# Second attention: scores from fp32 products of 32 rows in four row tiles instead of bf16 splits sent through DRAM

**Profile.** How to read it: one execution, slowest core, us unless ns; L and a number is a source line. 1 busy time by engine, 2 the same in 40 slices (tenths; PEclk the granted TensorE clock), 3 DMA queues, 4 the chain that set the end, 5 groups by cost and what they waited for, 6 DMA issues and landing times.

```text
span 190.9 us, 3474 instructions; the slowest of 8 cores (184.9 to 190.9 us)
## 1 busy us (share of the span) xinstructions
PE 131.4 (69%) x1112; PEld 81.7 (43%) x1112; DVE 105.2 (55%) x223; ACT 89.6 (47%) x172; POOL 52.7 (28%) x80
## 2 busy tenths in 40 slices
PE   6590000009859469898699339999985889999990
PEld 1450000003359125455465114434333479899990
DVE  1748999999502689872637606677512253121133
ACT  0478764423004794552154207797870284433423
POOL 4006676571859620820130301113100100000000
PEclk9967555555966799999999855999998899898889
DMA  7600000000854999500004251000000000000000
GB/s 142 180 0 2 0 2 0 0 0 3 170 52 49 258 299 332 190 3 0 0 5 112 77 154 57 5 2 0 3 0 3 0 0 0 0 3 0 3 0 27
DMA packets 12314, 10.19 MB, mean 53 GB/s; under 512 B 8785, under 2 KB 10841, under 8 KB 11721
## 3 DMA queue, kind: packets, MB, share of 16 engines
q1 hardware_dynamic: 12025, 9.59, 20.0%
q10 hardware_dynamic: 176, 0.19, 0.4%
q0 software_dynamic: 96, 0.20, 0.3%
HBM read 8.20 MB, written 0.98 MB: 48 GB/s over the span
## 4 chain that ended last, share of the span: by engine, by line
PE 40%; DVE 18%; ACT 14%; issue 11%; DMA 10%; SPq 2%; POOL 2%; DVEq 1%; ACTq 1%; POOLq 0%
PE ps L773 8%; PE ps L754 7%; PE ps L626 5%; PE ps L638 5%; PE ps L601 4%; DMA Kt<-states 3%; DMA Qs<-q_scratch 3%; DMA k_scratch<-Kt 2%; PE ps L486 2%; PE ps L523 2%; ACT probs L898 2%; DMA early_sb<-early 2%; DVE M L1106 2%; POOL M L396 2%; DVE ampT L1181 1%
## 5 line engine op out<-in xcount | busy, mean ns | idle before, releaser
L486 PE MATMUL ps<-idle 128*128 128x512 bf16 x124 | 34.7, 439 | 32.7 <-DVE states L1122 28.3
L486 PEld LDWEIGHTS ps<-idle 128*128 128x128 bf16 x124 | 13.2, 110 | 50.9 <-issue 41.9
L1300 DVE TENSOR_REDUCE neg_max<-ps 128x2 f32<-128x1024 f32 x16 | 19.2, 1222 | 10.8 <-PE ps L601 10.7
L979 ACT ACTIVATE probs<-ps 128x512 f32<-128x512 f32 x32 | 18.4, 596 | 11.2 <-PE ps L626 10.5
L999 ACT ACTIVATE Z<-ps,late_sb 128x256 f32<-128x256 f32 x32 | 13.1, 475 | 12.7 <-PE ps L754 12.6
L773 PE MATMUL ps<-w_sb,Z 128*128 128x128 f32 x128 | 17.5, 298 | 0.5 <-ACT Z L999 0.5
L773 PEld LDWEIGHTS ps<-w_sb,Z 128*128 128x128 f32 x128 | 17.1, 212 | 1.3 <-issue 0.9
L754 PE MATMUL ps<-M,w_sb 128*128 128x256 f32 x64 | 16.2, 402 | 0.0
L1394 DVE SCALAR_TENSOR_TENSOR sq<-ps,weight,sq 128x128 f32<-128x128 f32 x16 | 5.5, 351 | 18.2 <-PE ps L773 18.0
L601 PE MATMUL ps<-states,Qs 128*128 128x512 bf16 x32 | 10.8, 427 | 6.0 <-DMA Qs<-q_scratch 5.6
L626 PE MATMUL ps<-Qs,states 128*128 128x256 bf16 x64 | 13.0, 301 | 0.6 <-ACT Qs L968 0.2
(11 more groups left out here) (218 smaller groups left out, 238.7 us busy)
## 6 DMA issues: line engine op xcount, KB each, us to landing
w_sb<-w SPq DMA_DIRECT2D x4, 1024.0 KB, 10.0
Z<-row_of SPq DMA_DIRECT2D x1, 864.0 KB, 12.1
states<-k_scratch SPq DMA_DIRECT2D x3, 288.0 KB
Kt<-states SPq DMA_DIRECT2D x4, 128.0 KB, 4.4
Qs<-q_scratch SPq DMA_DIRECT2D x3, 144.0 KB
k_scratch<-Kt SPq DMA_DIRECT2D x3, 128.0 KB
xT_sb<-xT SPq DMA_DIRECT2D x1, 256.0 KB, 3.3
x<-x_rows SPq DMA_DIRECT2D x1, 256.0 KB, 5.6
```

Of the source, the lines that this page charges most:

```text
L486: nc.tensor.matmul(ps[:, bank, :], idle[:, 0:P], idle[:], start=True, stop=True)
L979: nc.scalar.activation(probs[:, g % 2, k, j:j + 2, :].rearrange("p j t -> p (j t)"), ps[:, TILE_BANKS[k % 2], :], ACT.Exp).then_inc(s_prob ...
L1300: nc.vector.tensor_reduce(neg_max[:, p % 2, j * NQ:(j + 1) * NQ], ps[:, 2 * (u % 2):2 * (u % 2) + 2, :], AX, ALU.max, negate=True).then_in ...
```

**Old kernel.**

- time, median of 3 runs: 192.86 us (192.03 to 193.88)
- the profiled execution's own time: 192.77 us
- its span, slowest core (core 1): 190.9 us
- spans of the eight cores: 184.9 to 190.9 us
- granted TensorE clock of core 1, mean: 0.828
- busy, of the span: TensorE products: 131.4 us (69%)
- weight loads: 81.7 us (43%)
- VectorE: 105.2 us (55%)
- ScalarE: 89.6 us (47%)
- GpSimd: 52.7 us (28%)

**Reference program.**

```python
x = layernorm(x + first_attention(x))              # 8 heads, complex states, 4 circuits
...
def attention(x, w_qkv, b_qkv, w_o, b_o):          # x: (4, 512, 128), 16 heads of 8 channels
    q, k, v = jnp.split(x @ w_qkv + b_qkv, 3, axis=-1)
    ...
    scores = jnp.einsum('bqhd,bkhd->bhqk', q, k) / jnp.sqrt(jnp.float32(dh))
    probs = jax.nn.softmax(scores, axis=-1)
    ctx = jnp.einsum('bhqk,bkhd->bqhd', probs, v).reshape(B, T, D)
    return ctx @ w_o + b_o
h = x + attention(layer_norm(x, ln1_w, ln1_b), w_qkv, b_qkv, w_o, b_o)
out = layernorm(x + h + moe_ff(layer_norm(h, ln2_w, ln2_b), ...))
```

**Modification.** The columns of the query and key weights are laid out by unit with zeros between them: head j of a unit has rows 32j to 32j + 31, of which row 0 is for the maximum, rows 1 to 8 are its channels and the others are zero. So four products for the keys and four for the queries put every head into its place, and ScalarE copies them out in fp32, with the bias, which puts a one in row 0 of the keys. A pass is now an fp32 product of 32 rows, two heads of a pair in two row tiles, and the first pass of another pair, in the other two row tiles, is issued between the products of a quad (two heads, two blocks of 128 keys). The negative maxima are written into a zeroed array with 32 columns per head, transposed in fp32, and added by VectorE to the queries (`Qm`). The stores and loads through DRAM, the 0/1 matrix and its load, the splits on ScalarE, VectorE and GpSimd, and the copies of the maxima on ScalarE are gone. Maxima and transposed maxima share four PSUM banks in turns of two. The weight array for queries and keys is 128x1024 instead of 128x256, and GpSimd scales its query half. The diff, cut:

```diff
-        xn, xnT, rest_k, rest_q = within(W, (NT, E), (S,), (S,), (OWN,))
+        xn, xnT = within(W, (NT, E), (S,))
         rstd2, eps_sq = sb("rstd2", [P, NT]), sb("eps_sq", [P, 1])
-        bias_q2 = sb("bias_q2", [P, 1])
-        parts_q, parts_k = within(Kt, (PARTS, OWN), (PARTS, S), dt=BF16)
-        Qs = sb("Qs", [P, UNITS, HPU, OWN], BF16)
-        (Ks,) = within(states, (UNITS, HPU, S), dt=BF16)
+        bias_q2 = sb("bias_q2", [P, UNITS])
+        Qs, Qm = within(Kt, (UNITS, OWN), (UNITS, OWN))
+        (Ks,) = within(states, (UNITS, S))
         (v_b,) = within(Z[0], (NT, MH, VCOL))
-        neg_max, max_parts = sb("neg_max", [P, 2, 2 * NQ]), sb("max_parts", [P, 2, 2 * NQ, PARTS], BF16)
+        neg_max = sb("neg_max", [P, 2, NQ, HPU, ROWS])
         ctx_sb, ctx_t, ctxT, h, acc, result = within(sq2, (2, OWN), (NQ, E), (OWN,), (NQ, E), (NQ, E), (NQ, E))
         inverse = sb("inverse", [P, NQ, HPU])
...
-        TILE_BANKS, MAX_BANK, CTX_BANK = (4, 5), 7, 6
+        TILE_BANKS, CTX_BANK = (4, 5, 6), 7
+        N_WEIGHTS = 5
+        QUADS = 4 * UNITS
+        def pass1_beside(t):
+            g, n = divmod(t, 4)
+            p, q = ((2 * g + 3, 0), (2 * g + 2, 1), (2 * g + 3, 1), (2 * g + 4, 0))[n]
+            return (p, q) if p < PAIRS else None
+        slot_of = {}
+        for item in ((0, 0), (0, 1), (0, "max"), (1, 0), (1, 1), (1, "max"), (2, 0)):
+            slot_of[item] = len(slot_of)
+        for t in range(QUADS):
+            if pass1_beside(t):
+                slot_of[pass1_beside(t)] = len(slot_of)
+            if t % 4 >= 2 and 2 * (t // 4) + t % 4 < PAIRS:
+                slot_of[2 * (t // 4) + t % 4, "max"] = len(slot_of)
+        pass1_count = {}
+        for p, q in slot_of:
+            if q != "max":
+                pass1_count[p, q] = len(pass1_count) + 1
+        def slot_bank(item):
+            return 2 * (slot_of[item] % 2)
...
-            sp.wait_ge(s_expin, 2)
-            sp.dma_start(row_of[:], a["row_of"]).then_inc(d_spread, 16)
-            def store_k(n, ready):
-                sp.wait_ge(ready, 1)
-                sp.dma_start(k_scratch[:, n].rearrange("g d j t -> g (d j) t"), parts_k[:, n, :]).then_inc(s_k_stored, 16)
-            def store_q(n, ready):
-                sp.wait_ge(ready, 1)
-                sp.dma_start(q_scratch[:, :, n].rearrange("g d j t -> (g d) j t"), parts_q[:, n, :]).then_inc(s_q_stored, 16)
-            store_k(0, s_hi_k)
-            store_q(0, s_hi_q)
-            store_k(1, s_mid_k)
-            store_q(1, s_mid_q)
-            store_q(2, s_lo_q)
-            store_k(2, s_lo_k)
-            sp.wait_ge(s_clear, 1)
-            sp.wait_ge(s_k_stored, PARTS * 16)
-            for g in range(1, UNITS):
-                src = k_scratch[g].rearrange("b d j t -> (b d) (j t)").unsqueeze(1)
-                sp.dma_start(Ks[0:K_ROWS, g, :, :].rearrange("r j t -> r (j t)"),
-                             src.to_broadcast([PARTS * MD, PARTS, HPU * S])).then_inc(s_load[g], 16)
-                if g == 1:
-                    sp.wait_ge(s_q_stored, PARTS * 16)
-                src = q_scratch[g].rearrange("d a j t -> (d a) (j t)").unsqueeze(0)
-                sp.dma_start(Qs[0:K_ROWS, g, :, :].rearrange("r j t -> r (j t)"),
-                             src.to_broadcast([PARTS, MD * PARTS, HPU * OWN])).then_inc(s_load[g], 16)
...
-            pool.wait_ge(s_x0b, 1)
-            then(nc.gpsimd.memset(Qs[64:P].rearrange("p g j t -> p (g j t)").bitcast(U32), 0))
+            nc.gpsimd.memset(neg_max[:], 0.0).then_inc(s_clear_max, 1)
             pool.wait_ge(s_k_halves, 2)
             pool.wait_ge(s_k_neg, 2)
             pool.wait_ge(s_qk_moved, (2 * NT - POOL_MOVES) * 16)
             pool.wait_ge(s_q_moved_pool, POOL_MOVES * 16)
-            then(nc.gpsimd.memset(Ks[64:P].rearrange("p g j t -> p (g j t)").bitcast(U32), 0))
-            ones = Ks[K_MAX:K_ALL].rearrange("p g j t -> p (g j t)").bitcast(U32)
-            then(nc.gpsimd.memset(ones, TWO_ONES))
             then(nc.gpsimd.memset(v_b[:], 0.0))
             nc.gpsimd.memset(v_b[:, :, :, MD:MD + 1], 1.0).then_inc(s_clear, 1)
-            pool.wait_ge(d_weights, 4 * 16)
-            nc.gpsimd.tensor_scalar(w_qkv2[:, 0:E], w_qkv2[:, 0:E], MD ** -0.5, None, ALU.mult).then_inc(s_q_scaled, 1)
+            pool.wait_ge(d_weights, N_WEIGHTS * 16)
+            nc.gpsimd.tensor_scalar(w_qk2[:, 0], w_qk2[:, 0], MD ** -0.5, None, ALU.mult).then_inc(s_q_scaled, 1)
             nc.gpsimd.tensor_scalar(bias_q2[:], l("bias_q2"), MD ** -0.5, None, ALU.mult).then_inc(s_q_scaled, 1)
-            pool.wait_ge(d_ident, 16)
...
+            def keys_queries(g):
+                pe.wait_ge(s_xnT, 2)
+                if g == 2:
+                    pe.wait_ge(s_keys, 1)
+                    pe.wait_ge(s_queries, 2)
+                if g == 3:
+                    pe.wait_ge(s_keys, 2)
+                    pe.wait_ge(s_queries, 3)
+                nc.tensor.matmul(ps[:, KEY_BANKS[g], :], w_qk2[:, 1, g, :], xnT[:], start=True, stop=True).then_inc(s_k_ps, 1)
+                nc.tensor.matmul(ps[:, QUERY_BANKS[g], 0:OWN], w_qk2[:, 0, g, :], xnT[:, 0:OWN], start=True,
+                                 stop=True).then_inc(s_q_ps, 1)
+            def rows_of(p, j):
+                n = 2 * (p % 2) + j
+                return slice(ROWS * n, ROWS * (n + 1))
+            def pass1(p, q):
+                g, bank = p // 2, slot_bank((p, q))
+                pe.wait_ge(s_keys, g + 1)
+                pe.wait_ge(s_queries, g + 1)
+                if slot_of[p, q] >= 2:
+                    pe.wait_ge(s_drained, slot_of[p, q] - 1)
+                for j in range(2):
+                    r = rows_of(p, j)
+                    mm = nc.tensor.matmul(ps[:, bank + j, :], Qs[r, g, q * P:(q + 1) * P], Ks[r, g, :], start=True, stop=True)
+                mm.then_inc(s_pass1, 1)
+            def maxima(p):
+                item, half = (p, "max"), p % 2
+                pe.wait_ge(s_drained, max(slot_of[p, 1] + 1, slot_of[item] - 1))
                 for q in range(NQ):
-                    mm = nc.tensor.matmul(ps[:, 2 * (u % 2) + q, :], Qs[:, g, j, q * P:(q + 1) * P], Ks[:, g, j, :],
-                                          start=True, stop=True)
-                mm.then_inc(s_pass1, 1)
-            def maxima(p):
-                if p >= PAIRS:
-                    return
-                pe.wait_ge(s_split, p + 1)
-                if p:
-                    pe.wait_ge(s_maxrow, p)
-                for n in range(2 * NQ):
-                    mm = nc.tensor.matmul(ps[0:PARTS, MAX_BANK, n * P:(n + 1) * P], max_parts[:, p % 2, n, :], ident_b[:],
-                                          start=True, stop=True)
+                    mm = nc.tensor.matmul(ps[64 * half:64 * (half + 1), slot_bank(item), q * P:(q + 1) * P],
+                                          neg_max[:, (p // 2) % 2, q, 2 * half:2 * half + 2, :].rearrange("p j r -> p (j r)"),
+                                          ident[:], start=True, stop=True)
                 mm.then_inc(s_maxT, 1)
-            def tile(p, k):
-                n = p * NT + k
-                if k == 0:
-                    pe.wait_ge(s_maxrow, p + 1)
-                if n >= 2:
-                    pe.wait_ge(s_prob2, n - 1)
-                for j in range(2):
-                    g, i = divmod(2 * p + j, HPU)
-                    mm = nc.tensor.matmul(ps[:, TILE_BANKS[k % 2], j * OWN:(j + 1) * OWN], Ks[:, g, i, k * P:(k + 1) * P],
-                                          Qs[:, g, i, :], start=True, stop=True)
-                mm.then_inc(s_tile, 1)
+            def quad(t):
+                g, n = divmod(t, 4)
+                p, first = 2 * g + n % 2, 2 * (n // 2)
+                pe.wait_ge(s_drained, slot_of[p, "max"] + 1)
+                for k in range(2):
+                    for j in range(2):
+                        item = 2 * t + j
+                        if k == 0 and item >= 3:
+                            pe.wait_ge(s_prob2, item - 2)
+                        r = rows_of(p, j)
+                        mm = nc.tensor.matmul(ps[:, TILE_BANKS[item % 3], k * OWN:(k + 1) * OWN],
+                                              Ks[r, g, (first + k) * P:(first + k + 1) * P], Qm[r, g, :], start=True, stop=True)
+                        if k == 1:
+                            mm.then_inc(s_tile, 1)
+                    if k == 0 and pass1_beside(t):
+                        pass1(*pass1_beside(t))
...
-            warm(WARM[8], 1)
-            pe.wait_ge(s_clear, 1)
-            pe.wait_ge(s_identb, 1)
-            pe.wait_ge(s_spread_b, 1)
-            ALL = range(PARTS)
-            spread_queries(0, (0,))
-            spread_keys(0, (0, 1))
-            spread_queries(0, (1, 2))
-            spread_queries(1, ALL)
-            spread_keys(0, (2,))
-            spread_keys(1, ALL)
-            spread_queries(2, ALL)
-            spread_queries(3, ALL)
-            pass1(0)
```

(204 more changed lines are left out.)

76 lines of the change are left out of this document (11 added, 65 removed).

**Outcome.** Change in run time: +6.7%.

The changed kernel takes 206.75 us (median of 10 runs, 205.95 to 210.55) against 193.42 us (10 runs) for the kernel before in the same series: ratio 1.0675, 95% interval 1.0508 to 1.0842. It is slower by about 13 us. The first four variants were timed on one chip, the changed kernel again and both alterations together on another, each beside the kernel before on the same chip, so they are compared by their ratios. The per cents and microseconds put on a difference of two ratios are shares of the time of the kernel before.

A forecast was written before the change was run, and what follows sets the result against it. The stage was taken to wait first for data, then for TensorE. Terms 11.5, 16, 8, 4 and 2.5 us summed to 42 us against 47.0, so 5 us saved: 188 us, range 181 to 199.

The forecast's parts named there:

- The start and what is removed: Stage from key product to last context product, 47.0 us before; splits, spreading products and both DRAM trips go.
- Ahead of the first quad: New stage until the first quad: keys and queries, first pass, VectorE's chain and transposes, 11.5 us in all.
- VectorE's chain: Before the first quad, after a first pass: four maxima at 1.22 us, the value copy and two additions, 6.5 us.
- 3 us for keys and queries: Start of the new stage: products and copies of keys and queries, 3 us.
- Sixteen quads at 1.0 us each: Quads with the first pass beside them, all four row tiles side by side: 1.0 us each, 16 us.
- Contexts and transposes: In the new stage: context products 8 us, transposes of maxima and contexts 4 us.
- waits: In the new stage: 2.5 us of waits for VectorE, whose own work there is about 27 us.
- The way to the other side: Row-tile pairs don't overlap; first pass adds about 0.9 us to each of eleven quads: 198 us; slower overall 0.22.

The follow-up runs named there:

- The first four variants: Changed kernel with bf16 scores, 1.0100; first pass behind the quad's first product, 1.0417; behind the whole quad, 1.0501; another order ahead of the first quad, 1.0672.
- both alterations: Changed kernel with keys and queries of the scores in bf16 and the first pass issued behind the quad's first product; ratio 0.9958.

**Why the kernel got slower, and where the prediction failed.**

The main cause of the outcome is that the score products of both passes became fp32 products. With keys and queries in bf16, in the same shapes and order, the ratio to the kernel before fell from 1.0693 to 1.0100: 11 of the 13 us. Packing the heads in row tiles gives part of the cost of fp32 back, not all. The work of a quad with its first pass, four products of 256 columns and two of 512, took 0.97 us as bf16 products of the kernel before, one behind the other. As fp32 products in row tiles it takes 1.18 to 1.26 us when nothing holds it, and 0.58 us in the same row tiles in bf16; a quad of four alone takes 1.06 us in fp32 and 0.32 us in bf16. So even fp32 products that wait for nothing are slower here than what they replaced. The Trainium skill, page "FP8 and Floating Point Precision", section "TensorE Precision Notes", says that true fp32 takes four passes through the array. The trace agrees: at full clock an fp32 product of 256 columns takes 0.43 us, four bf16 products of 256 columns take 0.44 us in the chain of the kernel before. Four fp32 products of 0.43 us in two row tiles took 1.06 us, so two row tiles at work gave back a factor of 1.6 of the four.

The second cause is the order in TensorE's queue. The first pass stood behind a product that waits for ScalarE's exponential, so the other two row tiles, which had work, stayed empty. With the first pass moved one product forward alone the ratio was 1.0417, 5 us less. Behind all four products of the quad it was 1.0501, so the place in the middle was the worst of the three. With both alterations it was 0.9958, and the two middle units took 7.2 us at full clock, as before the change. The two effects overlap: with bf16 products the same move was worth 1.4% and not 2.8%. And part of what the order saved was the clock: the first unit went from 12.0 us at a granted clock of 0.72 to 8.8 us at 0.82, but between two cores with full clock from 9.3 to 8.0 us.

The forecast was 188 us, range 181 to 199; measured were 206.75 us. The stage was forecast at 42 us and took 60.8. Step by step:

- The start and what is removed were right: the stage before is 47 us long, and the DMA trips vanished from it.
- Ahead of the first quad 11.5 us were forecast, against 17.6 before. It took 16.9. The sum held VectorE's chain and 3 us for keys and queries, about one set; TensorE is busy for about 8 us with the products of the four sets alone (5.3 us those of 512 columns, 3.1 us those of 256). In the queue TensorE puts the keys and queries of all four units, the values and five first passes ahead of the first quad, and is busy for 14.3 of the 16.9 us; I had counted a part of them as if they ran beside VectorE's chain at no cost. Putting the products in another order moved the first quad forward by 0.7 to 2.4 us on six cores and left the time as it was (ratio 1.0672). So of the 6 us to be gained from the missing DRAM trips only 0.7 came. With the score products in bf16 this stretch took 13.0 and, with the first pass moved too, 14.2 us.
- Sixteen quads at 1.0 us each, 16 us, were forecast. They took 24.2 us. This is the step that failed most. The 1.0 us was twice the measured 0.50 us of four context products, which work side by side in four column tiles, and assumed that all four row tiles are full from the quad's first product to its last. That is nearly true of the quads that find their bank free (1.26 and 1.18 us in the second unit); the two others of that unit took 1.87 and 1.78 us. Nor was 1.0 us set against what it replaces: the kernel before needed 0.97 us for the same products, so even as forecast the quads gained nothing.
- Contexts and transposes were forecast at 12 us and took 9.6 + 5.5 = 15.1 us. The forecast had 0.50 us for a group of context products; at full clock a group took 0.57 us. Maxima are now transposed in fp32, and part of this ran at half clock (0.72 granted in the first unit).
- For waits 2.5 us were allowed; TensorE had no product for 4.5 us, of which 2.7 us was the wait of the context products for VectorE's normalisation.
- These four misses, 5.4, 8.2, 3.1 and 2.0 us, are the whole way from 42 to 60.8 us.
- The way to the other side that was named, pairs of row tiles that don't overlap, for 198 us, is not what happened: they overlap, as the 1.18 us quads show. The time went past 198 us by the terms above.

What stays open: whether wider packing of the same fp32 products (four heads of one pass at once) would fill the array better; it was not tried. Nor is it shown what decides on which cores the clock falls in the first unit.

**What to carry to other kernels.**

A bf16 split that already fits one product is hard to beat with true fp32: here the packing had to give back a factor of 3.5 (3.42 us of fp32 products in a row against 0.97 us) only to break even, and four row tiles gave 2.9, two 1.6. Count products in the array over time, not row tiles in the layout. In an engine's queue, work for an idle part of the array must stand ahead of the product that waits; one product's place was worth 5 us here, a part of it through the clock. And when a round trip through DRAM is removed, ask what ran during it, and what its replacement costs the engine that was waiting.

**What the runs showed of the hardware.**

Products of row tiles that write all 128 columns, to different PSUM banks, run side by side: six fp32 products that would take 3.42 us in a row (an estimate from the trace: four of 0.43 us, and two of twice that for twice the columns) took 1.18 us. The Trainium skill, page "TensorEngine Tiling (Array Packing)", section "Gotcha 1: PSUM Pressure", says that different row tiles write to different PSUM banks; this kernel does so throughout, and no run here shows the other case.

The clock of the first unit differed between kernels in a way that I had not expected. With bf16 scores and the first pass moved forward the first unit was granted 0.57 on core 0 and took 8.0 us, where the next one took 7.2 us at full clock; on the eight cores it took 8.0 to 8.6 us. With bf16 scores alone it was granted 0.52 and took 9.0 us against 7.7. In the changed kernel it was granted 0.72 on core 0; there TensorE had been at full clock, with products for 3.24 of 5.0 and 3.01 of 4.0 us, before it was granted 0.51 from 117 to 121 us. With the first pass moved forward, where TensorE had products during the whole unit (8.80 of 8.80 us), it was 0.82. But core 2 of the changed kernel had full clock in the whole unit, with products for 8.27 of 9.30 us, so the kernel alone does not decide it. On a core the half clock cost 2.7 us in this unit (12.0 against 9.3 us). So a part of what fewer passes save is lost again to the clock, and a part of what the better order saves is the clock.
